# Graph attention and expert mixing on one core: a maximum by TensorE, node numbers copied by ScalarE, and a rewritten mixing stage

## The chip, the core and the metric

The kernel runs on one NeuronCore of a Trainium2 chip. The core has TensorE (PE in the profile, its weight loads PEld), VectorE (DVE), ScalarE (ACT), GpSimd (POOL), and SyncE (SP), which here only issues DMAs; 16 DMA engines move data between HBM and on-chip memory. The metric is device time in microseconds (us) for one execution; smaller is better.

## What is computed

An early-fusion model in three parts. Images (128 of them) become 17 tokens of width 64, which pass four transformer layers and are joined with 32 text tokens to 49 nodes per image, 6272 nodes in all. Then comes one attention over the 49 nodes of an image, which gives `x`. The last part, the one changed here, is a graph attention over 262144 random edges plus one self loop per node; its scores choose two of four experts for each node:

```python
h = (x_flat @ W_gat).reshape(M, HEADS, NUM_EXPERTS)
a_src = (h * att_src).sum(-1)
a_dst = (h * att_dst).sum(-1)
e = leaky_relu(a_src[src] + a_dst[dst], 0.2)
ee = exp(e - segment_max(e, dst)[dst])
alpha = ee / (segment_sum(ee, dst)[dst] + 1e-16)
agg = segment_sum(h[src] * alpha[:, :, None], dst).reshape(M, 16) + b_gat
scores = layernorm(agg, ln_gamma, ln_beta).reshape(M, 4, 4).mean(1)
topk_s, topk_i = top_k(scores, 2); w = softmax(topk_s)
out = x-shaped zeros
for ei in range(4):
    g = where(topk_i == ei, w, 0.0).sum(-1)
    out += g[..., None] * (gelu(x @ W1[ei] + b1[ei]) @ W2[ei] + b2[ei])
```

`x` here is the layer-normalised state `h`, and the output is `h` plus this (`hid` below holds `h` and is added to). Edges whose target lies beyond the last node are dropped. A source beyond the last node reads the last node; such edges are only counted per target (`last_counts`), and the rest, the regular ones, are summed one by one.

## The kernel before

Five stages run one after the other, each in a block of its own with a barrier of all engines behind it: the patch embedding with the sorting of the edges, the transformer, the fusion stage (`fuse_and_expert`), the edge stage (`route_edges`), the mixing stage (`mix_experts`). Inside a stage the engines run their own programs and meet at semaphores. There is no scheduler: the order on each engine is the order in which the code is written.

**Fusion stage.** 16 chunks of 8 images in a software pipeline. VectorE also decodes the sorted edges there (`decode_tokens`, `decode_places`). It writes the tables `hidden`, `expert_out` (6272 KB) and `src_table`, one row of 28 numbers for each node, to HBM.

**Edge stage.** Each of the 128 partitions holds 2048 edges, sorted so that a column has targets with nearby token numbers in all partitions, regular edges first. A round takes 8 columns, that is 8 x 128 edges; the partition with the most regular edges sets the number of rounds, here 45, run two at a time by `edge_pairs`. Where a partition has no regular edge left, its key is zero, and it gathers the row of node 0. In a round

- GpSimd copies the 8 columns of node numbers (`next_nodes`, L1650) and issues 8 indirect DMAs (`gather`, L1654), each of which fetches 128 rows of `src_table` into `gathered0` or `gathered1`. Gathers of a round need the values of the round two before it taken (`src_taken`), and the node numbers copied (`copied`);
- VectorE makes one-hot matrices of the target's image and of its token, the latter in a window of 16 (L1861, L1869), picks the target's numbers out of PSUM (L1882, L1885), waits for the gathered rows (`src_in`) and makes the logits (L1889 to L1895), spreads the values (L1906) and weighs the gathered rows (L1901);
- ScalarE copies and widens one-hot matrices (L1691, L1694) and takes the exponential (L1697);
- TensorE turns the image's one-hot matrix (L1740), fetches the target's numbers (L1747), and adds the edges up in PSUM, one partition an image (`add_up`, L1761).

Before the rounds VectorE splits `a_dst` in three bf16 parts (L1818), and GpSimd takes the largest `a_src` of each head over all partitions (L1667), from which a bound on every target's largest logit comes. VectorE then makes the contribution of the self loops and the clamped edges (`dense`, L1832 to L1852). Rounds start with the one-hot matrices of rounds 0 and 1.

**Mixing stage.** VectorE normalises, ranks the four scores by six comparisons, and adds the experts up. GpSimd takes the power -0.5 of the variance (L2001), ScalarE one exponential (L2006). SyncE loads `rows_m`, `hid` and `eo_m`, and stores the output (L1993).

## Time and profile before

| | us |
|---|---|
| three runs, median (lowest to highest) | 1693.66 (1691.89 to 1697.82) |
| the profiled execution, its own time | 1699.15 |
| its span | 1697.2 |
| edge stage, first to last instruction | 1088.1 to 1629.5 |
| mixing stage with its store | 1631.3 to 1697.2 |
| mean granted TensorE clock | 0.844 of full speed |

The page of the profile gives each engine's busy time over the span: PE 1246.9 us, DVE 1030.5, ACT 737.5, POOL 465.5. These are averages over stages with different limits; what limits a stage is read from that stretch of the trace alone. Times in the trace are us from the start of the span. In a row of the timeline, the bracket at the end says how long the engine was idle ahead of the instruction and what ended the wait; "issue" means nothing that the profile shows.

### The profile page before, as it was taken

What the parts mean: (1) busy time and instruction counts of PE and PEld (TensorE: products, weight loads), DVE (VectorE), ACT (ScalarE), POOL (GpSimd) and SP (SyncE); (2) the same over time, 40 slices, a digit from 0 to 9 for tenths busy, and PEclk for the clock granted to TensorE, in tenths of its full rate; (3) what the DMA queues carried; (4) which work ended last, traced back from release to release, by engine and by line L of the source; (5) the groups of instructions that cost most, each with busy time, mean ns of one, the idle gap of its engine ahead of it and who ended that gap; (6) DMA issues with size and microseconds to landing.
All of it is one profiled execution on the core that took longest, in us unless ns stands there. A gap on an engine that the chain in (4) does not pass through costs nothing. (4 is left out here: it accounts for less than half of the span.)

```text
span 1697.2 us, 24827 instructions
## 1 busy us (share of the span) xinstructions
PE 1246.9 (73%) x8222; PEld 893.5 (53%) x8223; DVE 1030.5 (61%) x1958; ACT 737.5 (43%) x1273; POOL 465.5 (27%) x537
## 2 busy tenths in 40 slices
PE   2999999806899999999726999646767666676520
PEld 1655568606677777777514777434544444454410
DVE  7999937632466656665645565265656655555438
ACT  3999994000466666667301666122222222222200
POOL 0000000020011101000122121257767776776410
PEclk9999999655999999999655999767878888887765
DMA  9567440021000000000020222201101111116640
GB/s 209 86 101 123 75 76 1 1 45 44 1 1 1 2 2 1 2 1 1 8 53 9 53 53 63 53 9 11 11 10 11 11 11 10 11 11 9 8 190 38
DMA packets 103633, 59.88 MB, mean 35 GB/s; under 512 B 40274, under 2 KB 102306, under 8 KB 102690
## 3 DMA queue, kind: packets, MB, share of 16 engines
q1 hardware_dynamic: 91746, 51.55, 14.6%
q0 software_dynamic: 11520, 5.18, 6.0%
q10 hardware_dynamic: 288, 2.10, 0.4%
q8 instruction: 49, 0.80, 0.2%
q14 instruction: 30, 0.25, 0.0%
HBM read 47.35 MB, written 12.50 MB: 35 GB/s over the span
## 5 line engine op out<-in xcount | busy, mean ns | idle before, releaser
L1761 PE MATMUL psum_r<-spread_val,hot_f 128*128 128x320 f32 x704 | 279.9, 554 | 153.6 <-DVE spread_val L1906 153.6
L1654 POOL DMA_INDIRECT gathered<-src_table,node x360 | 344.3, 956 | 146.9 <-issue 106.0
L1761 PEld LDWEIGHTS psum_r<-spread_val,hot_f 128*128 128x128 f32 x704 | 162.0, 242 | 224.4 <-issue 198.2
L1694 ACT ACTIVATE hot_f<-hot_b 128x1024 f32<-128x1024 bf16 x45 | 91.5, 2033 | 330.5 <-PE psum_r L1761 329.3
L757 POOL TENSOR_TENSOR stat_v<-stat_v,half_v 119x4 f32<-119x4 f32 x45 | 45.3, 1007 | 426.9 <-DVE stat_v L1023 426.9
L386 PE MATMUL acc_e<-by_col,w_ext 96*66 96x256 f32 x512 | 123.0, 387 | 25.2 <-ACT by_col L344 24.8
L344 ACT ACTIVATE by_col<-pix 96x2048 f32<-96x2048 f32 x32 | 125.5, 3921 | 30.5 <-DMA pix<-in_x_dram 25.3
L347 ACT ACTIVATE sq_col<-pix 96x2048 f32<-96x2048 f32 x32 | 126.0, 3936 | 4.7 <-PE acc_e L389 4.7
L1906 DVE TENSOR_TENSOR spread_val<-hot_tok_r,psum_r 128x1280 f32<-128x1280 f32 x88 | 126.8, 1481 | 0.0
L389 PE MATMUL acc_e<-sq_col,pick_sq 96*66 96x256 f32 x512 | 120.6, 381 | 2.2 <-ACT sq_col L347 1.6
L821 PE MATMUL psQ_v<-mask_right_v,mask_left_v 128*119 128x476 bf16 x472 | 114.0, 380 | 4.3 <-ACT q_v L795 3.0
L803 ACT ACTIVATE P_v<-psS_v,peak_v 119x119 f32<-119x119 f32 x304 | 105.1, 368 | 2.5 <-DVE peak_v L1057 2.2
L386 PEld LDWEIGHTS acc_e<-by_col,w_ext 96*66 96x66 f32 x512 | 69.2, 142 | 68.3 <-issue 37.1
L941 PE MATMUL psO_v<-v_v,pT_v 119*119 119x64 f32 x608 | 80.7, 277 | 20.9 <-DVE X L1062 20.7
L1882 DVE TENSOR_TENSOR picked<-psum_r,hot_tok_r 128x512 f32<-128x512 f32 x45 | 31.1, 691 | 100.4 <-PE psum_r L1747 100.0
L389 PEld LDWEIGHTS acc_e<-sq_col,pick_sq 96*66 96x66 f32 x512 | 68.4, 140 | 43.7 <-issue 11.3
L323 POOL TENSOR_TENSOR stat_e<-stat_e,half_e 128x16 f32<-128x16 f32 x2 | 5.9, 2930 | 309.4 <-DVE stat_e L560 301.5
L941 PEld LDWEIGHTS psO_v<-v_v,pT_v 119*119 119x119 f32 x608 | 71.2, 188 | 34.2 <-ACT pT_v L788 17.3
L538 DVE TENSOR_TENSOR hot_img_p<-img_b,iota_pb 128x1024 bf16<-128x1024 bf16 x68 | 47.0, 691 | 50.1 <-PE hist L369 44.1
L821 PEld LDWEIGHTS psQ_v<-mask_right_v,mask_left_v 128*119 128x119 bf16 x472 | 59.8, 140 | 31.1 <-issue 6.1
L1257 POOL TENSOR_TENSOR stat_f<-stat_f,half_f 98x4 f32<-98x4 f32 x32 | 34.4, 1075 | 149.2 <-DVE stat_f L1481 111.1
L788 ACT ACTIVATE pT_v<-psP_v 119x476 f32<-119x476 f32 x76 | 42.9, 564 | 62.9 <-PE psP_v L912 62.9
(389 smaller groups left out, 2491.5 us busy)
## 6 DMA issues: line engine op xcount, KB each, us to landing
pix<-in_x_dram SPq DMA_DIRECT2D x96, 256.0 KB
expert_out<-eo_f SPq DMA_DIRECT2D x16, 392.0 KB
eo_m<-expert_out SPq DMA_DIRECT2D x1, 6272.0 KB
gathered<-src_table,node POOLq DMA_INDIRECT x360, 2.4
hidden<-H SPq DMA_DIRECT2D x16, 98.0 KB
hid<-hidden SPq DMA_DIRECT2D x1, 1568.0 KB
out_dram<-hid SPq DMA_DIRECT2D x1, 1568.0 KB, 5.1
dst<-in_L_ffn_edge_index_dram ACTq DMA_DIRECT2D x1, 1024.0 KB
```

What stands on the lines that cost most here:

```text
L344: act.activation(by_col[slot][:], columns, ACT.Copy).then_inc(col_ready[slot], 1)
L347: last = act.activation(sq_col[slot][:], columns, ACT.Square)
L386: last = pe.matmul(acc[s][:, 0:GP], w_ext[:, c * JC + j, :], by_col[slot][:, j, :], start=(c + j == 0), stop=False)
L389: last = pe.matmul(acc[s][:, 0:GP], pick_sq[:], sq_col[slot][:, j, :], start=False, stop=(c == NC - 1 and j == JC - 1))
L538: dve.tensor_tensor(hot_img[q][:], spread(img_b[:, at], 1, 128), iota_b[:], ALU.is_equal)
L803: last = act.activation(P[i % 3][:, h, :], psS[0:T, h // 2, h % 2 * T:(h % 2 + 1) * T], ACT.Exp, bias=peak[i % 3][:, h:h + 1], accum_out=m ...
L821: pe.matmul(bank[0:T, 0:HEADS * T], mask_left[:], mask_right[:], start=True, stop=True, skip_group_check=True)
L941: last = pe.matmul(to, pT[i % 2][:, h, :], v[i % 6][:, n * D:(n + 1) * D], start=(h == 0), stop=(h == HEADS - 1))
L1654: pool.indirect_dma_start(gathered[n][:, k, :], None, src_table, bass.IndirectOffsetOnAxis(ap=node[n][:, k:k + 1].bitcast(U32), axis=0))\
L1694: act.activation(hot_f[n][:], hot_b[n][:].rearrange("p i k -> p k i"), ACT.Copy).then_inc(cast, 1)
L1761: last = pe.matmul(psum[:, bass.ds(place, WIN * TF)], hot, spread_val[s][:, base:base + WIN * TF], start=False, stop=False, skip_group_che ...
L1906: dve.tensor_tensor(spread_val[s][:, 0:HB * width * TF] .rearrange("p (k t f) -> p k t f", k=HB, f=TF), spread(hots(n, wide)[:, at, :], 3, ...
```

## The change

Five edits in the last three stages.

1. **Constants move to the fusion stage.** `iota_r`, `iota_rb`, both identities and `zeros_r` are made there: on GpSimd ahead of its first power, on VectorE at the end of `decode_tokens`.
2. **The largest `a_src`** comes by TensorE: it turns the 128 x 4 maxima, VectorE reduces them to 4 and puts them on a diagonal, and a matmul with ones spreads them to all partitions. The one-hot matrices of rounds 0 and 1 are made first on VectorE, and the self loops' sums go straight to `agg`. TensorE starts on rounds 0 and 1 while VectorE is at that; the matmuls that clear the sums stand behind the second set of transposes.
3. **Node numbers** of later rounds are copied by ScalarE, at the start of its round.
4. **The closing matmuls** have 1 column in place of 500, and one copy to `agg` is gone.
5. **The mixing stage**: its loads are issued by SyncE at the start of the edge stage; the root is taken by ScalarE and inverted by VectorE; gamma is applied ahead of it, the sum over heads comes before beta; six comparisons become three on 3, 2 and 1 columns of scores; the ranks' start is set by GpSimd; the output is made and stored in two pieces.

```diff
@@ fuse_and_expert, POOL, then DVE at the end of decode_tokens @@
+            pool.iota(iota_f[:], pattern=[[1, 128]], base=0, channel_multiplier=0,
+                      allow_small_or_imprecise_dtypes=True).then_inc(fixed_set, 1)
+            identity(pool, fixed_set, 1, ident_r[:])
...
+                dve.wait_ge(fixed_set, 3)
+                dve.memset(zeros[:], 0.0)
+                dve.tensor_copy(iota_b[:], spread(iota_f[:], 2, RB))
+                d_chain.step(dve.tensor_copy(ident_b[:], ident_r[:]))
@@ route_edges, SP @@
+            for to, source_rows in mix_loads:
+                sync.dma_start(to, source_rows).then_inc(mix_in, 16)
+            sync.wait_ge(mix_in, 16 * len(mix_loads))
@@ route_edges, POOL @@
-            identity(pool, ident_set, 0, ident_f[:])
-            pool.wait_ge(copied, 1)
+            pool.wait_ge(copied, 2)
             gather(0)
-            pool.wait_ge(top_ready, 1)
-            pool.partition_all_reduce(top[:, 1, :], top[:, 0, :], 128, bass.bass_isa.ReduceOp.max)\
-                .then_inc(top_all, 1)
...
                     pool.wait_ge(src_taken, r + 1)
                     pool.sem_inc(passed, 1)
-                    pool.wait_ge(copied, r + 2)
+                    pool.wait_ge(nodes_ready, r + 1)
                     pool.sem_inc(passed, 1)
                     gather(1 - n)
-                    pool.wait_ge(src_in[n], 16 * RB * (at // 2 + 1))
-                    pool.sem_inc(passed, 1)
-                    next_nodes(n, r + 2)
@@ route_edges, ACT @@
-            act.wait_ge(dense_logit, 1)
-            act.activation(z[:], z[:], ACT.Exp).then_inc(dense_exp, 1)
-            act.wait_ge(decoded, 1)
             count = act.value_load(count_i[0:1, 0:1], min_val=0, max_val=COLS)
...
                 widen(0)
+                act.wait_ge(dense_logit, 1)
+                act.activation(z[:], z[:], ACT.Exp).then_inc(dense_exp, 1)
...
+                        act.wait_ge(src_in[n], 16 * RB * (at // 2 + 1))
+                        act.activation(node[n][:], source[:, columns(r + 2)], ACT.Copy).then_inc(nodes_ready, 1)
@@ route_edges, PE @@
-            pe.wait_ge(decoded, 1)
+            small = psum[:, 6 * 512:7 * 512]
+            pe.wait_ge(top_ready, 2)
+            pe.transpose(small[0:GH, 0:128], top[:, 0, :], ident_f[:]).then_inc(top_turned, 1)
+            pe.wait_ge(diag_ready, 1)
+            pe.matmul(small[:, 128:128 + GH], ones[:], top_diag[:], start=True, stop=True).then_inc(top_spread, 1)
...
                 for n, size in sums:
-                    last = pe.matmul(psum[:, n * 512:n * 512 + size], zeros[:, 0:128], zeros[:, 0:size],
+                    last = pe.matmul(psum[:, n * 512:n * 512 + 1], zeros[:, 0:128], zeros[:, 0:1],
@@ route_edges, DVE, in the split of a_dst @@
+                if n == 0:
+                    dve.wait_ge(top_turned, 1)
+                    ch.step(dve.reduce_max(top_all[:], psum[0:GH, 6 * 512:6 * 512 + 128], AX.X))
+                if n == 1:
+                    dve.tensor_scalar(top_diag[:], ident_f[0:GH, 0:GH], top_all[:, 0:1], None, ALU.mult)\
+                        .then_inc(diag_ready, 1)
@@ mix_experts, ACT and DVE @@
+            act.activation(stat[:, 1, :], stat[:, 0, :], ACT.Sqrt, bias=eps[:, 0:1], scale=1.0 / GF).then_inc(dev_ready, 1)
...
-            dve.tensor_scalar(var, total, 1.0 / GF, EPS, ALU.mult, ALU.add).then_inc(var_ready, 1)
-            dve.wait_ge(rstd_ready, 1)
-            then(dve.tensor_tensor(y[:], y2[:], spread(rstd, 2, GF), ALU.mult))
...
+            for apart in range(1, EXPERTS):
+                n = EXPERTS - apart
+                then(dve.tensor_tensor(better[:, :, 0:n], score[:, :, apart:], score[:, :, 0:n], ALU.is_gt))
+                then(dve.tensor_tensor(rank[:, :, 0:n], rank[:, :, 0:n], better[:, :, 0:n], ALU.add))
+                then(dve.tensor_tensor(rank[:, :, apart:], rank[:, :, apart:], better[:, :, 0:n], ALU.subtract))
```

How the order moves on GpSimd in the loop over pairs of rounds. Before, each set of 8 gathers is followed by a copy of node numbers:

```order
L1673 REGISTER_ALU
L1675 REGISTER_ALU
L1654 DMA gathered<-src_table,node 128x28 x8
L1678 ISA
L1650 ISA
L1650 COPY node<-source 128x8
L1675 REGISTER_ALU
L1654 DMA gathered<-src_table,node 128x28 x8
L1650 ISA
L1650 COPY node<-source 128x8
```

Now the gathers stand alone:

```order
L1681 REGISTER_ALU
L1668 DMA gathered<-src_table,node 128x28 x8
L1681 REGISTER_ALU
L1668 DMA gathered<-src_table,node 128x28 x8
```

The copies have gone to ScalarE. At the start of the edge stage VectorE's program was this (`top` is the maximum over a partition's nodes, `hot_b` a one-hot matrix, `z_r` the logits of the self loops):

```order
L1807 MEMSET zeros_r 128x512
L1809 CAST iota_rb<-iota_r 128x1024
L1811 TENSOR_REDUCE top<-src_rows 128x4
L1813 CAST ident_r<-ident_rf 128x128
...
L1818 CAST dst_parts<-rest 128x196
L1832 TENSOR_TENSOR z_r<-src_rows 128x196
L1833 TENSOR_TENSOR raw_bound<-src_rows,top 128x196
L1835 SCALAR_TENSOR_TENSOR bound<-raw_bound 128x196
...
L1635 COMPARE_AND_BRANCH
L1861 TENSOR_TENSOR hot_b<-img_r,iota_rb 128x1024 x2
```

It is now this:

```order
L1114 UNCONDITIONAL_BRANCH
L1814 UNCONDITIONAL_BRANCH
L1822 TENSOR_TENSOR hot_b<-img_r,iota_rb 128x1024 x2
L1827 MEMSET ones_r 4x128
L1829 TENSOR_REDUCE top<-src_rows 128x4
L1834 CAST dst_parts<-src_rows 128x196
L1838 TENSOR_REDUCE top_all<-psum_r 4x1
...
L1834 CAST dst_parts<-rest 128x196
L1853 TENSOR_TENSOR z_r<-src_rows 128x196
L1855 TENSOR_TENSOR z_r<-src_rows,last_row 128x196
L1857 COPY top<-psum_r 128x4
```

The constants are gone from the front, the one-hot matrices have come there from behind the self loops' work, and two small steps for the maximum stand inside the split. In the mixing stage VectorE went, from the variance (`stat_m`) to the ranks, through this before, with the last three rows repeated five times more:

```order
L2028 TENSOR_SCALAR stat_m<-stat_m 128x49
L2030 TENSOR_TENSOR y_m<-y_m,stat_m 128x784
L2031 TENSOR_TENSOR y_m<-y_m,rows_m 128x784
L2032 TENSOR_TENSOR y_m<-y_m,rows_m 128x784
L2033 TENSOR_REDUCE score<-y_m 128x196
L2034 TENSOR_SCALAR score<-score 128x196
L2037 MEMSET rank 128x49 x4
L2040 TENSOR_TENSOR better<-score 128x49
L2041 TENSOR_TENSOR rank<-rank,better 128x49
L2042 TENSOR_TENSOR rank<-rank,better 128x49
```

The same stretch of its program is now, with the maximum of the scores ahead of the ranks:

```order
L2031 TENSOR_REDUCE stat_m<-y_m 128x49
L2033 TENSOR_TENSOR y_m<-y_m,affine 128x784
L2034 TENSOR_SCALAR beta_sum<-beta_sum 128x4
L2035 TENSOR_REDUCE score<-y_m 128x196
L2037 RECIPROCAL stat_m<-stat_m 128x49
L2039 SCALAR_TENSOR_TENSOR score<-score,stat_m 128x196
L2040 TENSOR_TENSOR score<-score,beta_sum 128x196
L2041 TENSOR_REDUCE stat_m<-score 128x49
L2042 TENSOR_TENSOR gate<-score,stat_m 128x196
L2046 TENSOR_TENSOR better<-score 128x49x3
L2047 TENSOR_TENSOR rank<-rank,better 128x49x3
L2048 TENSOR_TENSOR rank<-rank,better 128x49x3
L2046 TENSOR_TENSOR better<-score 128x49x2
L2047 TENSOR_TENSOR rank<-rank,better 128x49x2
```

Three full-width passes (128x784) between variance and scores have become one, and the four memsets are gone from this engine.

## Rows read from the trace of the kernel before

**Rows 1.** Windows: busy us of PE, PEld, DVE, ACT, POOL; PEclk; DMA share; GB/s:

```profile
1131.00:1503.50 372.50, 261.65 (x1672) 182.56 (x1673) 222.99 (x380) 104.88 (x102) 268.32 (x309) 0.81 0.10 11
1503.50:1616.90 113.40, 71.05 (x434) 48.51 (x432) 55.23 (x95) 28.20 (x27) 63.52 (x74) 0.77 0.53 8
```

**Rows 2.** Waits in the edge rounds (1140 to 1626): total us, times, longest:

```profile
DVE logit L1889 <- DMA gathered<-src_table,node: 91.8, 42, 5.7
...
POOL gathered L1654 <- POOL node L1650: 32.4, 41, 0.8
```

**Rows 3.** Timeline, POOL, one edge round: start, us, engine, line, operation, idle before:

```profile
1428.58 0.20 POOL L1650 COPY node<-source 128x8 int32 x1
...
1438.35 0.94 POOL L1654 DMA_INDIRECT gathered<-src_table,node  x1 [0.30 <-issue]
1439.29 0.20 POOL L1650 COPY node<-source 128x8 int32 x1
1440.28 0.97 POOL L1654 DMA_INDIRECT gathered<-src_table,node  x1 [0.79 <-POOL node L1650]
```

**Rows 4.** Timeline, DVE, gathered rows' first use: an early round, the last two:

```profile
1254.70 0.19 DVE L1889 TENSOR_TENSOR logit<-gathered,from_dst 128x32 f32<-128x32 f32 x1 [0.67 <-DMA gathered<-src_table,node]
...
1594.29 0.19 DVE L1889 TENSOR_TENSOR logit<-gathered,from_dst 128x32 f32<-128x32 f32 x1 [4.39 <-DMA gathered<-src_table,node]
...
1606.91 0.19 DVE L1889 TENSOR_TENSOR logit<-gathered,from_dst 128x32 f32<-128x32 f32 x1 [3.55 <-DMA gathered<-src_table,node]
```

**Rows 5.** Timeline, all engines, start of the edge stage:

```profile
1094.10 0.47 DVE L1818 CAST dst_parts<-rest 128x196 bf16<-128x196 f32 x1
...
1107.68 0.36 DVE L1832 TENSOR_TENSOR z_r<-src_rows 128x196 f32<-128x196 f32 x1 [13.11 <-POOL top L1667]
...
1113.48 1.21 DVE L1852 TENSOR_TENSOR dense<-dense,from_last 128x980 f32<-128x980 f32 x1
...
1116.16 1.29 DVE L1861 TENSOR_TENSOR hot_b<-img_r,iota_rb 128x1024 bf16<-128x1024 bf16 x2 [1.48 <-issue]
...
1118.94 2.04 ACT L1694 ACTIVATE hot_f<-hot_b 128x1024 f32<-128x1024 bf16 x1
...
1120.84 0.69 DVE L1882 TENSOR_TENSOR picked<-psum_r,hot_tok_r 128x512 f32<-128x512 f32 x1 [3.19 <-PE psum_r L1747]
...
1123.73 0.33 DVE L1901 TENSOR_TENSOR psum_r<-gathered,ex_r 128x160 f32<-128x160 f32 x1 [0.29 <-ACT ex_r L1697]
...
1125.02 0.97 POOL L1654 DMA_INDIRECT gathered<-src_table,node  x1 [6.54 <-DVE psum_r L1901]
```

**Rows 6.** Timeline, POOL early in the fusion stage; DVE's first in the edge stage:

```profile
895.98 1.01 POOL L1257 TENSOR_TENSOR stat_f<-stat_f,half_f 98x4 f32<-98x4 f32 x1 [13.88 <-DVE stat_f L1481]
...
1088.32 0.48 DVE L1807 MEMSET zeros_r<- 128x512 f32 x1 [4.34 <-PEq L90]
...
1089.53 0.69 DVE L1809 CAST iota_rb<-iota_r 128x1024 bf16<-128x1024 f32 x1 [0.73 <-POOL iota_r L1661]
```

**Rows 7.** Timeline, end of the edge stage:

```profile
1620.83 5.26 PE L1795 MATMUL psum_r<-zeros_r 128*128 128x500 f32 x8 [3.94 <-issue]
1626.12 0.67 DVE L1944 COPY agg<-dense 128x980 f32<-128x980 f32 x1 [15.37 <-PE psum_r L1795]
```

**Rows 8.** Timeline of the mixing stage, then its DVE groups by line and form:

```profile
1635.90 0.98 DVE L2023 TENSOR_TENSOR y_m<-y_m,rows_m 128x784 f32<-128x784 f32 x1 [1.84 <-DMA rows_m<-in_L_ffn_ln_beta_dram]
...
1641.29 8.24 POOL L2001 TENSOR_TENSOR stat_m<-stat_m,half_m 128x49 f32<-128x49 f32 x1 [9.89 <-DVE stat_m L2028]
...
1663.50 3.43 DVE L2055 TENSOR_TENSOR part<-eo_m,gate 128x3136 f32<-128x3136 f32 x1
...
L2040 DVE TENSOR_TENSOR better<-score 128x49 f32<-128x49 f32 x6 | 1.5, 246 | 0.2
...
L2047 DVE TENSOR_TENSOR gate<-gate,rank 128x196 f32<-128x196 f32 x1 | 0.4, 363 | 0.0
```

**Rows 9.** The page, DMA issues: KB each, us to landing:

```profile
out_dram<-hid SPq DMA_DIRECT2D x1, 1568.0 KB, 5.1
```

240 lines of the change are left out of this document (119 added, 121 removed).

## The prediction

> **What bounds the kernel now.** I read the stretches of the edge stage first. In the 35 rounds from 1131 to 1503.5 no compute engine is full: PE is busy 262 us of 372.5, DVE 223, ACT 105 [rows 1]. POOL shows 268, but its issue gaps are not counted as busy, so its timeline decides. There one round is 8 gathers of 0.94 us with 0.30 us of issue ahead of each, a copy of the node numbers of 0.20, and 0.79 until the next gather starts, because that gather waits for the copy [rows 3]. The two copies stand 1439.29 - 1428.58 = 10.71 us apart, and 8 x 1.24 = 9.9 us of it is gathers. The other side agrees: over the rounds DVE waits 91.8 us for gathered rows, and POOL waits 32.4 us for its own copy [rows 2]. So GpSimd's issuing sets the pace of the edge stage. In the last rounds it is something else: DVE still waits 4.4 and 3.6 us for rows though POOL is a round ahead, the last two rounds stand 12.6 us apart [rows 4], and the DMA engines, 10% busy before, are 53% busy [rows 1]. There most partitions gather node 0's row, and I read this as the DMA engines being the limit.
>
> At the start of the stage VectorE stands idle for 13.1 us until the maximum over partitions is there; the split of `a_dst` had ended at 1094.57. The self loops' work ends at 1114.69, the values of round 0 at 1124.06, and only then may POOL issue round 2's gathers, at 1125.02 [rows 5]. That instant starts the paced rounds.
>
> In the mixing stage VectorE alone is the chain, but for a wait of 1.84 us for loaded rows and 8.24 us for the power on GpSimd [rows 8].
>
> **The change, part by part.**
>
> *Constants in the fusion stage: +1.4.* GpSimd waits 13.9 us for VectorE ahead of its second power [rows 6], and VectorE comes straight from decoding tokens, so what is put behind the decoding is on the path. It is the memset of 0.48, the cast of 0.69 [rows 6] and a cast of 128 columns; one of 196 took 0.47 [rows 5], so it is below that, and I take 0.25. Together 1.4, between 1.2 and 1.7. The additional GpSimd work lies in its wait ahead of the first power. In the edge stage the same work was hidden behind the load of `src_rows`, so nothing comes back there.
>
> *Start of the stage: -12.4.* I follow the new order with old durations. Both one-hot matrices (1.29) are ready before `src_rows` is there. The split ends at 1094.57 + 0.4 for two small steps = 1095.0. TensorE gets the diagonal at about 1094.2, and then loads four registers; VectorE spent 1.48 on two of them ahead of `hot_b` [rows 5], so 3.0: its transposes start at 1097.2. From the first `hot_b` (ends 1116.81 at half of 1.29) to the end of ScalarE's widening (1120.98) it took 4.15 [rows 5]: 1101.4. The exponential that stands behind the widening now makes VectorE wait until about 1102. Then the self loops: three passes like the 1.21 and a narrow one of 0.36 [rows 5, 8], 4.0: 1106.0. Three register loads, 2.2: 1108.2. From `picked` to the end of the values it took 1120.84 to 1124.06, 3.2, and the token one-hot before it 0.3: 1111.7; the gather follows 0.96 later as before, at 1112.6. That is 12.4 earlier than 1125.02. Bounds: 14.5 if register loads overlap, 9 if TensorE's or ScalarE's own start costs more.
>
> *Node numbers by ScalarE: -24.1 in the paced rounds.* POOL loses the copy, 0.20, and of the 0.79 behind it all but a gather's usual 0.30: 10.71 - 0.20 - 0.49 = 10.02 [rows 3]. For 35 rounds that is 0.69 x 35 = 24.1. ScalarE takes some 0.2 us a round. It does so right after the exponential of a round, ahead of the wait for TensorE at the widening, which it has anyway, and more than 5 us before POOL asks for the numbers. Next late are the rows' users: VectorE waited only 0.67 us for the rows in a round in which TensorE was slow [rows 4], and 91.8 / 42 = 2.2 on average [rows 2]. So most rounds have room for 0.69 and some just touch it. Bounds: 10 if the rows' users become the limit, 26 at best.
>
> *Last eight rounds: -2.* Limited by the DMA engines a faster POOL gives nothing; the first of them are not limited yet. Bounds 0 and 8 x 0.69 = 5.5.
>
> *Closing matmuls and the copy: -3.3 and -0.7.* 8 passes took 5.26, 0.66 each [rows 7]. With one column they keep their weight load. A weight load took 0.11 on the mean of the rounds (182.56 over 1673), in which the short bf16 ones are the more [rows 1]; for these f32 ones I take 0.25, so 2.0 is left. Bounds: 5.3 gained and nothing gained. The copy is 0.67 [rows 7].
>
> *Mixing stage: -14.4.* The wait of 1.84 goes, a small reduce comes: -1.7. The power of 8.24 goes, and a narrow step ahead of it of about 0.25: -8.5, with the square root on ScalarE beside gamma's pass (0.98) and the reduce over heads. Two full passes of 0.98 go; a narrow reciprocal, an add and the scaled multiply of 196 columns come, about 1.0: -0.9. Four memsets, at most 0.25 each by the 49-column row: -0.8. The ranks were 18 steps of 0.25 + 0.03; they become 9, of 147, 98 and 49 columns; by 0.363 for 196 and 0.246 for 49 [rows 8] they cost 0.36, 0.32 and 0.28: 5.0 to 2.9, -2.1. The exponential's wait is hidden, -0.4. The output's 8 passes of 3.43 become 16 halves. By 3.43 at 3136 columns and 0.98 at 784 the fixed part is 0.16, with the gap 0.19: +1.5. The store landed in 5.1 us [rows 9]; the second half, between 2.6 and 5.1, 3.6: -1.5. Together -14.4. Bounds -11 and -17.
>
> **Sum.** +1.4 - 12.4 - 24.1 - 2.0 - 4.0 - 14.4 = -55.5. The profiled execution took 1699.15, of which 1697.2 are its span, and becomes 1643.7. It stands 5.5 above the median of the runs, so against that median I say 1693.66 - 55.5 = 1638.
>
> **A rule against the moved loads.** The loads of `hid` and `eo_m` now run while rounds 0 and 1 are gathered. In the old order they were issued just after 1632.6 and no wait for them shows at the first use, 1663.5 [rows 8], so they take at most 30 us. In the worst case round 0's rows come with the last byte, at 1091 + 30 = 1121, where VectorE would want them at 1108.2 + 2.1 = 1110.3, and 11 us of the start's gain are lost. The Trainium skill (DMA: Bandwidth & Descriptors, section Queues, rings and completion order) says that each DMA engine takes turns between its queue rows packet by packet. By that rule a gather waits for a load's packet at a time and not for the whole load; no row here shows the two together. By the worst case the kernel comes to 1649, by the turns to 1638. The sum above is without this loss, since 30 us is a bound and the rounds' first wait only needs the first 8 of 16 gathers.
>
> **The rivals.**
> - *The forecast*: POOL stays the limit at about 10.0 a round: 1638, own range 1628 to 1648. Chance 0.66.
> - *TensorE and VectorE become the limit.* For it: the waits of 0.67. Against it: 2.2 on average. A round then falls by 0.3 in place of 0.69, 14 less: 1652. Chance 0.17.
> - *Gathers starve behind the loads*, as above, worst case: 1649. Chance 0.06.
> - *The hand-over does not get shorter.* POOL now waits for a semaphore of ScalarE's where it waited for its own, and if that wait costs the 0.79 even when long fulfilled, the rounds keep 10.5: 1656. Against it: gathers that follow gathers need 0.30. Chance 0.04.
> - *Better than forecast*: the last rounds gain in full and the closing matmuls vanish: 1630 or less. Chance 0.04.
> - *Slower*: TensorE's clock. The loop runs at 0.81 of full speed on average, between the levels 1.2 and 2.4 GHz [rows 1]. Its 262 us of work would be 424 at the low level. The rounds can take what is saved (56) and the idle left for POOL's sake (some 60); the kernel becomes slower once work grows by 116, that is at a mean of 0.81 x 262 / 378 = 0.56. With all of it at the low level: 1638 + 162 - 60 = 1740. Shorter idle stretches speak for a higher clock. Chance 0.03.
>
> **How the numbers follow.** The range 1625 to 1655 takes in the forecast's own range, the loads, and most of the second case. 0.3% (5 us) is about what a measurement of this kernel can tell from no change; every case but the last is far beyond it on the faster side, which makes 0.97. I take 0.03 off for what I have not seen, 0.02 of it to no change and 0.01 to slower: faster 0.94, same 0.02, slower 0.04.
>
> **What would show it.** POOL's gathers back to back, 0.30 between rounds too, and rounds 10.0 apart; no wait of POOL for ScalarE. Round 2's first gather some 24.5 us after the stage's start (36.9 now). VectorE's wait for rows near 1.5 a round. The last two rounds still 12 to 13 apart. Closing matmuls near 2 us. No wait above 1 us in the mixing stage, and 47 (60 now) from its start to the last add. Wrong would be: rounds above 10.3, a wait for `src_in` before round 2, or a granted clock below 0.75 in the rounds.

## The result, and the profile after

The changed kernel takes 0.9715 of the time before, 95% interval 0.9702 to 0.9728: 48 us less. The forecast was 1638 and its range 1625 to 1655. The median over all 12 executions of the changed kernel is 1697.1, outside the range: in 7 of them TensorE's mean granted clock was lower (0.794 to 0.825 in place of 0.851 to 0.855), the other five took 1645.5 to 1647.8, and every ratio here compares executions without the lower clock, of both kernels. The profiled execution took 1647.58, with a span of 1645.4; the pair of traces below is this one and that of before (1699.15, span 1697.2).

I cut both traces at the same events. The stage's start is its first issue on SyncE, the load of `src_rows`.

| us in the stretch | before | after | change | forecast |
|---|---|---|---|---|
| to the end of the transformer | 863.2 | 860.7 | -2.5 | 0 |
| fusion stage | 225.0 | 225.8 | +0.9 | +1.4 |
| edge stage's start to the first gather of round 2 | 36.9 | 31.5 | -5.4 | -12.4 |
| from there to the first gather of round 37 (35 rounds) | 379.5 | 356.0 | -23.5 | -24.1 |
| from there to the last logit | 102.4 | 100.0 | -2.4 | -2.0 |
| last logit to the mixing stage | 24.4 | 20.5 | -3.9 | -4.0 |
| mixing stage with its store | 65.9 | 50.9 | -15.0 | -14.4 |
| sum | | | -51.8 | -55.5 |

The first row is not from the change: over the other traces that same code took from 859.4 to 864.9, and 884.6 in one with a lower clock there. Without it the sum is -49.3, which agrees with the ratio. The second row cannot be read as a cost either: the changed kernel and the five of the experiments below that have the same fusion stage and no lower clock in it gave 223.8 to 225.8, and the one trace before has 225.0. Only one term is off by more than a microsecond, that of the stage's start.

Windows of the 35 rounds, first of the kernel before (its [rows 1] begin 6 us later), then of the kernel after, and the last eight of the kernel after; columns as in [rows 1]:

```profile
1125.00:1504.50 379.50, 263.56 (x1688) 183.96 (x1688) 227.93 (x389) 108.50 (x106) 273.31 (x315) 0.81 0.10 11
1118.00:1474.00 356.00, 258.42 (x1679) 180.35 (x1680) 228.08 (x389) 111.65 (x140) 267.24 (x280) 0.83 0.11 11
1474.00:1584.00 110.00, 70.68 (x435) 48.99 (x433) 55.42 (x96) 29.12 (x35) 61.20 (x64) 0.78 0.54 9
```

The work of PE is nearly what it was (258 against 264) in 23.5 us less, and the granted clock is 0.83, no lower than before. GpSimd now has 280 instructions, all gathers.

Timelines of the kernel after. GpSimd across a round's border, and ScalarE's share of it:

```profile
1433.85 0.94 POOL L1668 DMA_INDIRECT gathered<-src_table,node  x1 [0.30 <-issue]
1435.10 0.95 POOL L1668 DMA_INDIRECT gathered<-src_table,node  x1 [0.30 <-issue]
1436.35 0.95 POOL L1668 DMA_INDIRECT gathered<-src_table,node  x1 [0.30 <-issue]
...
1437.48 0.22 ACT L1701 ACTIVATE ex_r<-logit 128x32 f32<-128x32 f32 x1
1437.60 0.20 ACT L1721 ACTIVATE node<-source 128x8 int32 x1
```

No gather waits for the numbers: where [rows 3] have a copy and 0.79, the gaps within and between these rounds are 0.30, but for two stalls, 4.0 together, that the end of this document tells of. From 1118.07 to 1474.07, with the stalls, a round takes 356.0 / 35 = 10.17 on average.

The edge stage's start, from the timelines of VectorE, ScalarE, SyncE's queue and GpSimd:

```profile
1086.54 0.35 SPq L1653 DMA_DIRECT2D src_rows<-src_table  x1
...
1088.82 0.43 SPq L1656 DMA_DIRECT2D hid<-hidden  x1
1089.30 0.43 SPq L1656 DMA_DIRECT2D eo_m<-expert_out  x1
...
1097.74 2.04 ACT L1698 ACTIVATE hot_f<-hot_b 128x1024 f32<-128x1024 bf16 x1
...
1097.77 0.94 POOL L1668 DMA_INDIRECT gathered<-src_table,node  x1 [0.30 <-issue]
...
1099.80 1.28 ACT L1709 ACT_TABLE_LOAD   x1
1101.09 0.53 ACT L1709 ACTIVATE z_r<-z_r 128x392 f32<-128x392 f32 x1
...
1101.65 0.36 DVE L1868 TENSOR_TENSOR z_r<-z_r,last_counts 128x196 f32<-128x196 f32 x1 [5.01 <-ACT z_r L1709]
...
1109.24 1.07 DVE L1904 TENSOR_REDUCE from_dst<-picked 128x32 f32<-128x512 f32 x1
1114.98 0.19 DVE L1908 TENSOR_TENSOR logit<-gathered,from_dst 128x32 f32<-128x32 f32 x1 [4.67 <-DMA gathered<-src_table,node]
...
1116.05 0.33 DVE L1920 TENSOR_TENSOR psum_r<-gathered,ex_r 128x160 f32<-128x160 f32 x1 [0.29 <-ACT ex_r L1701]
...
1117.08 0.21 ACT L1721 ACTIVATE node<-source 128x8 int32 x1 [1.06 <-issue]
...
1118.07 1.09 POOL L1668 DMA_INDIRECT gathered<-src_table,node  x1 [9.14 <-ACT node L1721]
```

The wait for the maximum, 13.11 in [rows 5], is gone. VectorE is ready for round 0's rows at 1110.31. That looks like the 1110.3 of the forecast, but the stage starts at 1086.54 here and at 1088.14 in the trace that the forecast counts in: from the stage's start VectorE is ready at 23.8 where I had 22.2, so 1.6 late. Then it waits 4.67 for rows whose gathers GpSimd had issued by 1098.7. The values of round 0 are there at 1116.38, and the gather of round 2 starts 1.69 later, behind ScalarE's copy of the node numbers; before it was 0.96 ([rows 5]: 1124.06 to 1125.02). The tile view of `gathered` for 1088 to 1109 says how long these 16 gathers took to land:

```profile
DMA to landing us min/median/max: 8.2/11.7/17.7
```

For the first 8 alone, those of round 0, the median is 13.6. In the rounds from 1131 to 1151 the same view gives 2.3/2.4/3.3. What ran beside the first 16 is the load of `hid` and `eo_m`.

The last rounds, the closing matmuls, and two places of the mixing stage, from the timeline:

```profile
1561.43 0.19 DVE L1908 TENSOR_TENSOR logit<-gathered,from_dst 128x32 f32<-128x32 f32 x1 [4.04 <-DMA gathered<-src_table,node]
...
1574.10 0.19 DVE L1908 TENSOR_TENSOR logit<-gathered,from_dst 128x32 f32<-128x32 f32 x1 [3.38 <-DMA gathered<-src_table,node]
...
1588.23 1.80 PE L1809 MATMUL psum_r<-zeros_r 128*128 128x1 f32 x8 [3.98 <-issue]
...
1604.02 0.34 ACT L2008 ACTIVATE stat_m<-stat_m,eps_m 128x49 f32<-128x49 f32 x1
...
1605.21 0.45 DVE L2037 RECIPROCAL stat_m<-stat_m 128x49 f32<-128x49 f32 x1
...
1611.91 1.82 DVE L2060 TENSOR_TENSOR part<-eo_m,gate 128x1600 f32<-128x1600 f32 x1
```

The last two logits are 12.7 apart, as in [rows 4]. The closing matmuls take 1.8 (1.0 to 1.9 over the other traces) where [rows 7] have 5.26. The square root (0.34) lies beside VectorE's work, and what waits behind it has no idle time; 8.24 of GpSimd stood there in [rows 8].

### The profile page after: what moved, and what is told of

Read it like the earlier page. It is cut to its first block and busy times, and to the rows that moved or that the text cites. A ratio compares the mean times of both kernels' runs of the same rounds, so it can differ in the third digit from the quotient of the medians.

```text
span 1645.4 us, 24747 instructions
## 1 busy us (share of the span) xinstructions
PE 1237.2 (75%) x8225; PEld 888.2 (54%) x8226; DVE 1028.9 (63%) x1957; ACT 746.0 (45%) x1320; POOL 449.1 (27%) x495
## 5 line engine op out<-in xcount | busy, mean ns | idle before, releaser
L1769 PE MATMUL psum_r<-spread_val,hot_f 128*128 128x320 f32 x704 | 274.8, 546 | 133.9 <-DVE spread_val L1925 133.9
L1769 PEld LDWEIGHTS psum_r<-spread_val,hot_f 128*128 128x128 f32 x704 | 158.7, 237 | 203.0 <-issue 175.2
L386 PE MATMUL acc_e<-by_col,w_ext 96*66 96x256 f32 x512 | 123.9, 388 | 24.4 <-ACT by_col L344 23.7
```

What stands on the lines that cost most here:

```text
L386: last = pe.matmul(acc[s][:, 0:GP], w_ext[:, c * JC + j, :], by_col[slot][:, j, :], start=(c + j == 0), stop=False)
L1769: last = pe.matmul(psum[:, bass.ds(place, WIN * TF)], hot, spread_val[s][:, base:base + WIN * TF], start=False, stop=False, skip_group_che ...
```

## The experiments

Each kernel is the changed one with the edit shown. All ratios are to the kernel before, and the changed kernel's is 0.9715. In five traces (experiments 2, 4, 6, 7 and 9) TensorE's clock was lower in the stages ahead and these took longer; so I compare lengths from the edge stage's start. Five kernels with the start of the changed kernel (it among them; experiment 6 differs in one copy) give 30.1 to 32.0 for the start. In all five VectorE is ready for round 0's rows at 23.7 to 23.8, and the wait for them is 3.2 to 5.1: what varies is how late the rows land beside the loads.

**1. The loads later** (`e1_loads_later`)

```diff
+            for n in two:
+                sync.wait_ge(src_in[n], 16 * RB)
             for to, source_rows in mix_loads:
                 sync.dma_start(to, source_rows).then_inc(mix_in, 16)
```

> The changed kernel, with the five loads of the mixing stage held back until the rows of rounds 0 and 1 are gathered. Theory (the moved loads starve the first gathers): in the changed kernel VectorE waits 4.67 us at 1114.98 for round 0's rows, which landed 16 us and more after their issue; without the loads beside them they land well before 1110, the wait goes, and the gather of round 2 starts 26.5 to 27.5 us after the stage's start in place of 31.5. The time is then 1647.6 - 4.5 = 1643, a ratio to the kernel before near 0.969. Rival (the first gathers are slow by themselves, as the first ones of a stage): wait and start stay, 31.5, ratio 0.9715. Second rival (the loads, now beside rounds 2 and on, delay those gathers in their place): the start shortens to 27 but the rounds from 2 to 37 take 358 to 362 in place of 356.0, and the time is that of the changed kernel.

Measured: 0.9736 (0.9717 to 0.9754). The interval touches that of the changed kernel (0.9702 to 0.9728), so slower is not shown by the ratios, but 4.5 us faster, 0.969, is excluded. The start is 26.9, as the theory says, and round 0's rows are not waited for: the 16 first gathers land in

```profile
DMA to landing us min/median/max: 2.3/2.4/2.6
```

(tile view, 1091 to 1112). But the 35 rounds take 363.2. The timeline of VectorE and GpSimd shows where:

```profile
1128.02 1.07 DVE L1906 TENSOR_REDUCE from_dst<-picked 128x32 f32<-128x512 f32 x1
1139.48 0.19 DVE L1910 TENSOR_TENSOR logit<-gathered,from_dst 128x32 f32<-128x32 f32 x1 [10.40 <-DMA gathered<-src_table,node]
...
1144.20 0.98 POOL L1670 DMA_INDIRECT gathered<-src_table,node  x1 [8.19 <-DVE psum_r L1922]
```

and the windows of the same run show what ran beside: with the loads, the DMA engines are 86% busy at 341 GB/s; at the stage's start, without them, 24% at 55.

```profile
1090.00:1106.00 16.00, 7.36 (x47) 5.08 (x48) 7.19 (x20) 5.69 (x5) 12.27 (x14) 0.50 0.24 55
1113.00:1137.00 24.00, 9.86 (x65) 6.89 (x61) 10.19 (x20) 6.80 (x8) 15.33 (x16) 0.65 0.86 341
```

So the second rival holds. The loads as one burst cost 4 to 5 us beside the first gathers and 7.2 beside those of rounds 2 and 3. By the stretches early is the better of the two places, by 2.6.

**2. The loads in pieces** (`e7_pieces`)

```diff
-            for to, source_rows in mix_loads:
+            for to, source_rows in mix_loads[0:3]:
                 sync.dma_start(to, source_rows).then_inc(mix_in, 16)
...
+            for r, (to, source_rows, at) in enumerate(parts):
+                r += 1
+                sync.wait_ge(src_in[r % 2], 16 * RB * (r // 2 + 1))
+                sync.dma_start(to[:, at, :], source_rows[:, at, :]).then_inc(mix_in, 16)
```

(`parts` are 4 slices of `hid` and 17 of `eo_m`. It needs at least 22 rounds; here there are 45.)

> The changed kernel, with the loads of hid and eo_m cut into 21 pieces of about 0.4 MB, the first issued when the rows of round 1 are there and each further one a round later. Theory (the loads cost what a burst of them adds to gathers that are waited for: 4.67 us beside the first gathers, 7.2 us beside rounds 2 to 4; a piece takes some 1.7 us at 234 GB/s, and a round has 1 to 2 us between its rows' arrival and their use): the gather of round 2 starts 26.9 after the stage's start, the rounds from 2 to 37 keep 356 to 357, and the time is 1647.6 - 4.5 = 1643, ratio 0.969. Rival (any load beside gathers takes its own time from them, whole or in pieces): the rounds take 363 or more, ratio 0.973 or above.

Measured: start 26.8, the 35 rounds 355.6, so both halves of the theory hold: the same bytes beside the same gathers cost nothing once they come at 0.4 MB a round. The ratio's interval, 0.9707 (0.9677 to 0.9736), is too wide to tell 0.969 from 0.9715; the stretches tell it.

**3. The early exponential** (`e4_warm_exp`, with the loads of experiment 1)

```diff
             act.sem_inc(nodes_ready, 1)
+            act.activation(warm[:], zeros[:, 0:1], ACT.Exp)
```

> As the experiment with the loads held back, and ScalarE computes one exponential of a column of zeros as its first work in the edge stage. Theory: the table load of 1.28 us that stands at 1099.80 ahead of the self loops' exponential moves to where ScalarE is idle, VectorE's wait of 5.01 for that exponential becomes about 3.7, and the gather of round 2 starts another 1.3 earlier, at 25 to 26 after the stage's start; the time is 1641.5 to 1642. Rival (the wait is set by TensorE's transposes ahead of ScalarE's copies, not by the table): as with the loads alone, 1643.

ScalarE and VectorE, timeline:

```profile
1085.60 1.28 ACT L1696 ACT_TABLE_LOAD   x1 [8.73 <-PEq L90]
...
1097.73 0.53 ACT L1713 ACTIVATE z_r<-z_r 128x392 f32<-128x392 f32 x1
...
1098.29 0.36 DVE L1872 TENSOR_TENSOR z_r<-z_r,last_counts 128x196 f32<-128x196 f32 x1 [3.65 <-ACT z_r L1713]
```

The load of the table has moved to where nobody waits, the wait fell from 5.01 to 3.65, and the start from 26.9 to 25.3. The 35 rounds take 363.6, as in experiment 1, and the ratio is 0.9722 (0.9692 to 0.9751), so the 1641.5 that I expected, which had nothing for these rounds, is not reached. The forecast's 24.5 for this start had no table load in it and no load beside the gathers. With both out of the way VectorE is ready for the rows at 22.15, as forecast (22.2), and the start is 0.8 off. What is left is the gather of round 2 behind ScalarE's copy of the node numbers, 1.69 after the values in place of 0.96.

**4 and 5. The old maximum, with the loads early and late** (`e8_old_max`, `e10_old_max_later`)

```diff
             gather(0)
+            pool.wait_ge(top_ready, 2)
+            pool.partition_all_reduce(top[:, 1, :], top[:, 0, :], 128, bass.bass_isa.ReduceOp.max)\
+                .then_inc(top_here, 1)
...
-            pe.transpose(small[0:GH, 0:128], top[:, 0, :], ident_f[:]).then_inc(top_turned, 1)
-            pe.wait_ge(diag_ready, 1)
-            pe.matmul(small[:, 128:128 + GH], ones[:], top_diag[:], start=True, stop=True).then_inc(top_spread, 1)
```

(and VectorE's three steps that belong to them; the second kernel has the two waits of experiment 1 as well)

> The changed kernel with the maximum over partitions on GpSimd again, between the gathers of round 0 and round 1, everything else kept (order, loads, constants). Theory (in the changed kernel the first logit waits 4.67 us for rows behind the loads, so part of what the new maximum saves is lost there): before, VectorE waited 13.1 us for this maximum; it comes at about 1107.5, the self loops' work ends some 9.5 us later than now, at 1115, and the rows of round 0, there at 1115, are no longer waited for. The gather of round 2 starts 36 to 37 us after the stage's start (31.5 changed), the time is 1647.6 + 5 = 1652.6, ratio 0.9745. Rival (the maximum is worth its 9 to 10 us even beside the loads): start at 41, time 1657, ratio 0.977.

> The fourth corner of a square: the maximum on GpSimd as before, and the loads held back until rounds 0 and 1 are gathered. The other corners' starts, from the first issue of the stage to the gather of round 2: changed 31.5, loads later 26.9, old maximum 33.5. Theory (with the old maximum the loads were hidden, since no wait for rows stands ahead of its first logit): 33.5 again, so the maximum by TensorE is worth 6.6 without the loads beside it and 2.0 with them; and the loads again delay rounds 3 and 4, the rounds from 2 to 37 taking 362 to 364. Rival (the all-reduce on GpSimd is itself slowed by the loads): 31 or less.

The start in four versions (from the stage's first issue to the gather of round 2):

| | loads early | loads after rounds 0 and 1 |
|---|---|---|
| maximum on GpSimd | 33.5 | 32.2 |
| maximum by TensorE | 31.5 | 26.9 |

Timeline, VectorE in the first of these, and its wait for the maximum:

```profile
1147.56 0.36 DVE L1852 TENSOR_TENSOR raw_bound<-src_rows,top 128x196 f32<-128x196 f32 x1 [11.92 <-POOL top L1678]
...
1158.20 0.19 DVE L1898 TENSOR_TENSOR logit<-gathered,from_dst 128x32 f32<-128x32 f32 x1
```

With the maximum on GpSimd VectorE waits 11.9 for it, and the rows are there when it comes to the first logit. With TensorE's it waits 4.67 for the rows. So this edit is worth 5.3 us without the loads and 2.0 with them, which is as little as the start varies with the same code (30.1 to 32.0). Both of my expectations for the first kernel were too high (36 to 37, and 41); its one execution with a mean clock like the changed kernel's (0.858) took 1645.3, like that kernel, which gives no interval. The second kernel's ratio is 0.9761 (0.9729 to 0.9793), and its 35 rounds take 364.3, the loads' price again. The all-reduce itself had 6.94 of issue ahead of it beside the loads and 6.13 without them, so part of the rival is true too, some 0.8 us.

What is left of the start's gain, 36.9 to 33.5, comes with the old maximum too. By the order on the engines I put it down to the constants, the one-hot matrices and TensorE's work that were put ahead; this was argued and not tested.

**6. The copy back on GpSimd** (`e2_copy_pool`)

```diff
-                    pool.wait_ge(nodes_ready, r + 1)
+                    pool.wait_ge(copied, r + 2)
                     pool.sem_inc(passed, 1)
                     gather(1 - n)
+                    pool.wait_ge(src_in[n], 16 * RB * (at // 2 + 1))
+                    pool.sem_inc(passed, 1)
+                    next_nodes(n, r + 2)
...
-                        act.wait_ge(src_in[n], 16 * RB * (at // 2 + 1))
-                        act.activation(node[n][:], source[:, columns(r + 2)], ACT.Copy).then_inc(nodes_ready, 1)
```

> The changed kernel with the copy of the node numbers back on GpSimd, everything else kept. Theory (GpSimd's issuing sets the pace, and the copy with its wait cost 0.69 a round): the rounds from 2 to 37 go from 356.0 back to 379 to 380, the last rounds gain nothing, and the time is 1647.6 + 24 = 1672, ratio about 0.986. Rival (the rounds got faster because the constants, the loads or a clock differ): below +8, ratio below 0.977.

```profile
1465.51 0.94 POOL L1668 DMA_INDIRECT gathered<-src_table,node  x1 [0.30 <-issue]
1466.45 0.21 POOL L1664 COPY node<-source 128x8 int32 x1
1467.44 0.96 POOL L1668 DMA_INDIRECT gathered<-src_table,node  x1 [0.79 <-POOL node L1664]
```

The copy and the 0.79 are there again (timeline of GpSimd), the 35 rounds take 380.6, and the ratio is 0.9860 (0.9839 to 0.9881): 24.6 us, all of it in the rounds. At the stage's start the copy on GpSimd is the better one: the gather of round 2 follows the values by 0.97 here and by 1.69 in the changed kernel.

**7. A row of its own for partitions without edges** (`e3_spread_rows`)

```diff
...
+            d_chain.step(dve.tensor_scalar(first_row[:, 1:2], first_row[:, 0:1], 1.0 / NO_TOKEN, None, ALU.mult))
+            d_chain.settle()
+            d_chain.step(dve.scalar_tensor_tensor(source[:, 0:COLS], empty[:], first_row[:, 1:2],
+                                                  source[:, 0:COLS], ALU.mult, ALU.add))
```

(`first_row` is 49 times the partition's number, `empty` is `NO_TOKEN` where the key is zero)

> The changed kernel, but where a partition has no regular edge left it gathers a row of its own (node 49 times the partition's number) and no longer row 0; its edge counts for nothing either way. The program is the same but for one pass over 2048 columns at the start of the fusion stage, under its loads. Theory (in the last eight rounds the DMA engines are slow because nearly all partitions read one and the same row): the last logits, 12.7 to 15.3 us apart now, come 10.0 apart, the stretch from the gather of round 37 to the last logit falls from 100.0 to some 82, and the time to about 1630, ratio 0.961. Rival (the last rounds are slow for another reason, as the sheer number of descriptors or TensorE): no change, 1648, ratio 0.9715.

Measured: 0.9622 (0.9590 to 0.9654). Windows (the 35 rounds, the last eight) and the last logits:

```profile
1190.60:1545.60 355.00, 258.42 (x1679) 180.19 (x1680) 228.08 (x389) 111.36 (x140) 266.18 (x281) 0.83 0.11 11
1545.60:1629.60 84.00, 59.28 (x395) 41.20 (x393) 51.80 (x89) 26.24 (x33) 61.40 (x64) 0.84 0.11 11
```

```profile
1609.62 0.19 DVE L1917 TENSOR_TENSOR logit<-gathered,from_dst 128x32 f32<-128x32 f32 x1 [2.05 <-DMA gathered<-src_table,node]
1619.58 0.20 DVE L1917 TENSOR_TENSOR logit<-gathered,from_dst 128x32 f32<-128x32 f32 x1 [0.99 <-DMA gathered<-src_table,node]
1629.61 0.19 DVE L1917 TENSOR_TENSOR logit<-gathered,from_dst 128x32 f32<-128x32 f32 x1 [1.05 <-DMA gathered<-src_table,node]
```

The number of gathers and the bytes that they fetch are the same; in these rounds only the addresses differ. The DMA engines' busy share in the last rounds falls from 0.54 to 0.11, the last two logits are 10.0 apart in place of 12.7, and 16 us are gone.

**8. Every edge reads node 0** (`e9_one_row`)

```diff
-            dve.tensor_scalar(source[:, 0:COLS], keys_i, (1 << SRC_BITS) - 1, None, ALU.bitwise_and)
+            dve.tensor_scalar(source[:, 0:COLS], keys_i, 0, None, ALU.bitwise_and)
```

> The changed kernel, but every edge reads the row of node 0; this leaves the real sources out. The other side of the experiment in which partitions without edges read different rows. Theory (128 reads of one row by a gather are served more slowly than GpSimd issues gathers, 1.25 us each): every round takes what the last ones took, 13 us or more, the rounds from 2 to 37 450 to 550 in place of 356, and the DMA engines are busy far above the 12% of these rounds. Rival (the last rounds are slow for another reason, and the spread rows helped by chance of place): 356 as before.

```profile
1117.30:1581.80 464.50, 275.97 (x1645) 190.03 (x1646) 225.07 (x387) 115.85 (x140) 266.14 (x280) 0.75 0.86 9
```

The 35 rounds take 464.5 (window above), most of them 13.0 to 13.3, and the DMA engines are 86% busy at 9 GB/s. The one execution took 1769.7. Together with experiment 7 this shows what makes the last rounds slow: a round of 1024 reads of one row takes about 13.1 us, 13 ns a read, against the 10.0 that GpSimd takes to issue them.

**9. The old mixing stage** (`e5_old_mix`), the function as before, without its loads

```diff
-            act.activation(stat[:, 1, :], stat[:, 0, :], ACT.Sqrt, bias=eps[:, 0:1], scale=1.0 / GF).then_inc(dev_ready, 1)
+            pool.tensor_tensor(stat[:, 2, :], stat[:, 1, :], half[:], ALU.pow).then_inc(rstd_ready, 1)
...
-            for apart in range(1, EXPERTS):
+            for e in range(EXPERTS):
+                for j in range(e):
...
-            for n, (first, end) in enumerate(PIECES):
+            sync.dma_start(out, hid[:]).then_inc(stored, 16)
```

> The changed kernel with the arithmetic and the single store of the old mixing stage; its loads stay where the change put them. Theory (the shorter chain on VectorE is the gain of this stage, and not the moved loads): from the first operation on the sums to the end +13 us, 1660.5, ratio 0.9793; the square root, the ranks and the split store give 8.5, 2.1 and the rest. Rival (much of the gain was the loads' wait of 1.84 and what comes with a less busy DMA): +10 or less, ratio below 0.978.

```profile
1641.58 8.22 POOL L2001 TENSOR_TENSOR stat_m<-stat_m,half_m 128x49 f32<-128x49 f32 x1 [8.08 <-DVE stat_m L2027]
1649.83 0.97 DVE L2029 TENSOR_TENSOR y_m<-y_m,stat_m 128x784 f32<-128x784 f32 x1 [8.41 <-POOL stat_m L2001]
```

Measured: the stage takes 64.1 in place of 50.9, +13.2 (timeline above: the power and VectorE's wait for it); the ratio is 0.9783 (0.9753 to 0.9814). So of the 15.0 of this stage 13.2 are arithmetic and store. That leaves 1.8, as much as the wait for the loaded rows in [rows 8].

**10. The old closing matmuls** (`e6_old_close`)

```diff
-                    last = pe.matmul(psum[:, n * 512:n * 512 + 1], zeros[:, 0:128], zeros[:, 0:1],
+                    last = pe.matmul(psum[:, n * 512:n * 512 + size], zeros[:, 0:128], zeros[:, 0:size],
```

> The changed kernel with the eight closing matmuls over all columns of their sums, as before. Theory: they take 5.3 us in place of 1.8, all of it on the path from the last add_up to the mixing stage: that stretch 20.45 to 23.9, the time 1651, ratio 0.9735. Rival (the sums' last columns are waited for anyway): no change, 0.9715.

```profile
1588.58 5.30 PE L1809 MATMUL psum_r<-zeros_r 128*128 128x500 f32 x8 [3.98 <-issue]
```

From the last logit to the mixing stage it takes 24.0 in place of 20.5 (19.4 to 20.5 in all traces with the one column), so 3.5 or a little more; the ratio, 0.9735 (0.9704 to 0.9767), is on the same side and too wide for so small a step.

**11 and 12. Put together** (`b1_best`: experiments 2, 3 and 7; `b2_exp_first`: this, and one more)

```diff
                 out_of_psum(wide)
-                act.wait_ge(hot_ready, 1)
-                widen(0)
                 act.wait_ge(dense_logit, 1)
                 act.activation(z[:], z[:], ACT.Exp).then_inc(dense_exp, 1)
+                act.wait_ge(hot_ready, 1)
+                widen(0)
```

> Three things together on the changed kernel: the loads in pieces, the early exponential on ScalarE, and a row of its own for each partition without regular edges. If the three terms add up: start 25.3 (31.5 changed), rounds from 2 to 37 355 to 357, from there to the last logit 84 (100), so 1647.6 - 6.2 + 0 - 16 = 1625, ratio 0.958. If the pieces disturb the gathers: 1632, ratio 0.962.

> The version of three edits (loads in pieces, early exponential on ScalarE, spread rows), and in addition ScalarE computes the self loops' exponential ahead of the widening of the first one-hot matrix (2.05 us) and no longer behind it. Theory: VectorE's wait for that exponential, 3.65, falls by 1.9, and so does GpSimd's wait ahead of round 2's first gather (3.28): start 23.6 to 23.8 in place of 25.6, the rest as in that version, time 1.9 below it, ratio 0.9567. Rival (the later widening holds up the first add_up and gives it back): start 23.7, but rounds from 2 to 37 1 to 2 longer, ratio 0.9578.

The first takes 0.9578 (0.9552 to 0.9603) of the time before: start 25.6, the 35 rounds 355.8, then 83.3 to the last logit, and the terms add up. The second has a start of 23.5, 356.0 and 83.4, and takes 0.9564 (0.9543 to 0.9586). Its timelines of VectorE and GpSimd:

```profile
1099.89 0.36 DVE L1885 TENSOR_TENSOR z_r<-z_r,last_counts 128x196 f32<-128x196 f32 x1 [1.60 <-ACT z_r L1724]
```

```profile
1111.73 1.08 POOL L1684 DMA_INDIRECT gathered<-src_table,node  x1 [0.84 <-ACT node L1738]
```

The 2 us between the two can be seen in the start and in VectorE's wait (3.60 to 1.60), not in the ratios. GpSimd now waits 0.84 in all before round 2: its 360 gathers stand nearly back to back from the stage's start. Both are faster than the changed kernel, by 1.4% and 1.6%.

## Why the prediction was right, and where it was wrong

**What bounds the kernel.** Right. GpSimd's issuing sets the pace of the 35 rounds, and removing the copy gave 23.5 of the 24.1 forecast; experiment 6 gives 24.6 back. The hand-over through ScalarE costs nothing in these rounds, and the next limit is not reached: VectorE waits 42.6 us for rows in 28 of these rounds, 1.5 each. That this is the 1.5 of the forecast is luck: its 2.2 before took in the last eight rounds, and in these 35 it was 62.0 in 33, 1.9 each.

**The start of the stage, -12.4: wrong by 7.0.** This is the term of the sum that was mis-sized, and three things make it up. First the loads: "The sum above is without this loss, since 30 us is a bound and the rounds' first wait only needs the first 8 of 16 gathers". The first 8 gathers were just as late. They landed 8 to 18 us after their issue beside the 7840 KB of `hid` and `eo_m`, and in 2.4 without them. That cost 4.67. Taking it as a rival of chance 0.06 and a worst case of 11 was too little: a load that fills the DMA engines had to stand in the sum with a price, as neither nothing nor all. Experiments 1 and 2 show that it is the burst that costs.

Second, "The exponential that stands behind the widening now makes VectorE wait until about 1102", which is 13.9 from the stage's start: it came at 15.1 (1101.65 here). The chain has no load of the exponential's table, 1.28. Before, ScalarE had it as its first work of the stage, where nobody waited:

```profile
1088.14 1.28 ACT L1686 ACT_TABLE_LOAD   x1 [10.37 <-PEq L90]
```

With the new order on ScalarE it stands behind the widening, and moving it away brought VectorE from 23.8 to 22.15 (experiment 3). The widening itself costs another 2.0 (experiment 12); my chain had that. Third, "the gather follows 0.96 later as before": it follows 1.69 later, since it now waits for ScalarE's copy, and 0.97 with the copy on GpSimd (experiment 6). The three are 4.7, 1.6 and 0.7. So of the forecast's signs "no wait of POOL for ScalarE" failed here, and the first of these three is its "wait for `src_in` before round 2".

The rule that I weighed against it (the Trainium skill, DMA: Bandwidth & Descriptors, section Queues, rings and completion order) says that an engine takes turns between its rows packet by packet, and drains a whole packet, of typically 9 to 17 descriptors, before it switches. I read it as "a gather waits for a load's packet at a time and not for the whole load", and took that for nothing. The trace neither shows packets of a gather nor contradicts the turns: gathers were not held until the load's end (the loads of experiment 1 needed 22.8 us, and the gathers beside them 5.6 to 12.4), but a median of 8.7 in place of 2.4 is far from nothing.

**The maximum by TensorE.** I did not price it apart. Of [rows 5]' wait of 13.1 the change as it stands keeps a gain of about 2.0, since the rows are waited for next.

**Last eight rounds, -2.** Right in size (-2.4), and the cause named ("most partitions gather node 0's row, and I read this as the DMA engines being the limit") is now shown more closely: the DMA engines are busy because of the one address (experiments 7 and 8), and not because of the number of reads.

**Closing matmuls and copy, -4.0; constants, +1.4; mixing stage, -14.4.** The first and the last came at -3.9 and -15.0. The +0.9 of the fusion stage is within what that stage varies by, so a cost of the constants is not shown, neither 1.4 nor any other. The square root is hidden as said. The copy's and the matmuls' rows carried these sums well.

**The base: the step that put the time outside the range.** "It stands 5.5 above the median of the runs, so against that median I say 1693.66 - 55.5" takes the stages ahead of the change at the length that three executions gave them. The only low clock that the prediction prices lies in the edge rounds, with a chance of 0.03 and no part in the range. In the experiments' traces it came in the fusion stage. Windows over the same 100 us of that stage in the kernel after and in experiment 2:

```profile
950.00:1050.00 100.00, 100.00 (x786) 74.65 (x785) 63.74 (x186) 63.15 (x94) 21.78 (x20) 1.00 0.23 57
950.00:1050.00 100.00, 100.00 (x422) 73.82 (x421) 35.81 (x105) 36.16 (x52) 13.04 (x12) 0.50 0.12 30
```

TensorE is busy all the time in both, at a granted clock of 1.00 in the first and 0.50 in the second, and does 786 and 422 instructions. In five profiled executions (experiments 2, 4, 6, 7 and 9) the clock fell to 0.50 within this stage, and the stage took 266 to 336 in place of 224 to 226; the 35 rounds behind it, but for the copy of experiment 6, took 355.0 to 355.6, as elsewhere. No trace was kept of the changed kernel's own executions with the lower clock. Measured beside it, the kernel before had a median of 1711.16 over 12 executions, so it has this too, and that the three executions behind 1693.66 were without it was luck. Why the clock falls stays open.

Between the two profiles the sum fares better: they differ by 51.6, of which 2.5 lie in the stages ahead of the change. By the ratio the change is worth 48.3, by its own stretches 49.3, and 55.5 - 49.3 = 6.2 is nearly all the start's term.

**The rivals.** TensorE or VectorE as the limit did not come. The hand-over costs nothing in the rounds and 0.7 once, at the start. The lower clock did not come in the rounds (0.83), where the prediction had it, but ahead of them. "Gathers starve behind the loads" did, at 4.67 of its 11, added to the forecast and not in place of it.

Open: the constants, the one-hot matrices and the order of TensorE's work at the stage's start were not taken apart, and neither was the cause of the low clock.

## What to carry to other kernels

When a wait is removed, look up what is second there: here the rows came 4.67 us late behind loads that the same change had moved, and the new maximum was worth 2.0 in place of 5.3. A transfer that is "hidden" beside latency-bound gathers is not free as a burst; cut it into one piece per round, small against the slack of a round. When two traces are compared, count from an event that both have: here 1110.31 and 1110.3 looked alike and were 1.6 us apart. Padding that points at one address is slow though it moves nothing of use: give each partition its own row.

## What the runs showed of the hardware

- **Many reads of one address are slow.** A round of 1024 reads of one row of 28 values takes 13.1 us, 13 ns a read, with the DMA engines 86% busy at 9 GB/s; the same gathers of different rows leave them 11% busy. It looks as if the reads were served one after the other; no run shows that.
- **A gather beside a large load lands late.** 2.4 us alone, and at the median 8.7 and 14.5 beside the load of 6272 KB (experiments 1 and 5), with the DMA engines 96 and 97% busy at 387 and 389 GB/s.
- **GpSimd stalls for about 2 us once in 112 gathers**, ahead of the 114th, the 226th and the 338th of the stage in each kernel: 2.2 and 2.2 before, 2.1 and 1.9 after, and at the third place 7.3 and 9.0, where the rows of one address are being read. With spread rows the third is 2.0 as well; with one row for all, each is 8 to 9. It behaves like a wait for earlier gathers to be finished; its cause was not tested. Timeline of GpSimd, the third place in the kernel after and in the last version:

```profile
1534.74 0.95 POOL L1668 DMA_INDIRECT gathered<-src_table,node  x1 [8.98 <-issue]
```

```profile
1520.76 0.94 POOL L1684 DMA_INDIRECT gathered<-src_table,node  x1 [1.96 <-issue]
```

- **TensorE can be held at 0.50 of its clock while it is busy without a break**: for the whole of the 100 us above in experiment 2, and then 422 instructions in place of 786.
- **A table load costs 1.28 us on ScalarE** and nothing more that shows: in the kernel after, the widening ended at 1099.78, the load began at 1099.80 and the exponential at 1101.09. The Trainium skill (ScalarE: Activation LUTs, section What ACT_TABLE_LOAD costs) has 1.283 us for the load, with which the trace agrees, and a drain of 1.38 more, which it does not show here; moving the load away shortened VectorE's wait by 1.36 (5.01 to 3.65).
